# One exponential over two key steps, and both softmax row sums inverted on ScalarE

## The chip, the cores and the metric

The kernel runs as one program on the 8 cores of a Trainium2 chip. A core has TensorE (PE: matmuls, with their weight loads as PEld), VectorE (DVE), ScalarE (ACT: activation functions), GpSimd (POOL) and SyncE (SP), which run side by side and wait for each other through semaphores. The metric is the device time of the slowest core in microseconds (us).

## The reference

One transformer layer: attention with rotary positions over 4 sequences of 4096 tokens, width 1024, 16 heads of 64, and after it a feed-forward part of width 4096 with quantized weights and activations. Only the attention's middle is touched by the change:

```python
B, S, D = x.shape
H = N_HEADS
hd = D // H
...
scores = jnp.einsum('bhqd,bhkd->bhqk', q, k) / math.sqrt(hd)
attn = jax.nn.softmax(scores, axis=-1)
ctx = jnp.einsum('bhqk,bhkd->bhqd', attn, v)
ctx = ctx.transpose(0, 2, 1, 3).reshape(B, S, D)
return ctx @ Wo.T
```

## The kernel before

Each core takes one half of one sequence's queries (TQ = 2048) against all S = 4096 keys. The program is a row of stages with a barrier between them: statistics of the layer norm, then V, K and Q, then the attention (from about 550 to 1804 us), then the output projection with the first pass over w2, its quantization, and the feed-forward matmuls. Every engine's instructions stand in an order written out by hand, and each engine executes its own in that order; a `wait_ge` holds back all that stands behind it on the same engine.

The attention works on two heads at a time, since 2 x 64 channels fill the 128 partitions. There are NP = 8 head pairs (m) by NTBQ = 4 groups of 512 queries (qh), so NBLK = 32 blocks, and each block has NTT = 32 steps j over 128 keys. A step on the three engines:

- TensorE: two score matmuls (L657, L662), one for each head, into the two 512-column halves of `ps2_S[it % 2]`, a PSUM tile of 128x1024; they use different halves of the array's rows, so they run together. `ps2_S` has two buffers, and step `it` waits until `it` has been reached by aEX, which counts one more than the exponentials done, so for exponential `it - 2`.
- ScalarE: one exponential of 128x1024 (L687) from `ps2_S` to `Et[it % 4]` in bf16, with a bias for each head pair. It waits for pSC (the scores) and for pAV, so that the buffer of `Et` is free.
- TensorE again, three steps later: two context matmuls (L622, L628), which add `Et` times V to `ps2_cA` and `ps2_cB`. V has 65 columns for each head, of which the last is ones, so row 64 of each result is the sum of the exponentials.

After the last step of a block the context matmuls of its last three steps are done. Then the two sums are inverted. For head A this is done by ScalarE (L693, L695: logarithm, then exponential of its negative, on one row of 512). For head B it is done by VectorE (L753, L755: reciprocal and a cast to bf16). TensorE spreads each inverse over 64 partitions (`rl_mm_a`, L639, behind the next block's scores of step 1; `rl_mm_b`, L646, behind those of step 2), both into `ps2_rl`. VectorE copies it (L758, L765) and multiplies the context by it (L760, L767), and then raises vEV, for which the next block's context matmul of step 0 waits. That matmul stands behind the scores of step 3 on TensorE. Beside this VectorE works on chunks of the weights w1 (two or three a block), which GpSimd loads.

The wait and the order that carry the steps on TensorE:

```python
if it >= 2:
    e.wait_ge(SM["aEX"], it)
e.matmul(ps2_S[it % 2][:, 0:512], ...
...
if j >= 3:
    do_av(j - 3)
```

PSUM is full in this stage: two score tiles of 128x1024 take four banks, `ps2_cA`, `ps2_cB`, `ps2_rl` and `ps2_m` the other four.

## Time and profile before

| | |
|---|---|
| Median of the runs | 2873.31 us (2 runs, 2871.39 to 2875.23) |
| The profiled execution | 2855.01 us |
| Its span on the slowest core (core 7) | 2853.4 us (cores 2840.5 to 2853.4) |
| Mean granted TensorE clock of the cores | 0.849 to 0.854 |
| PE, DVE, ACT, POOL busy | 2227.4, 1188.2, 1566.0, 181.5 us |

The profile is of one execution, on its slowest core. Busy times are a sum over instructions that lie beside each other on different engines. Matmuls are pipelined: a matmul's duration is longer than the time until the next can start, so the distances of their starts tell more than their durations. The granted clock is a share of TensorE's full 2.4 GHz, and 0.50 is 1.2 GHz. In the timeline a square bracket says how long the engine had been idle before the instruction, and what it had waited for; "issue" is no wait that the profile shows.

### The profile page before, as it was taken

Reading aid. Unit: us, or ns where it says so; the run is one execution under the profiler, and the core shown is the slowest. Engines: PE = TensorE matmul, PEld = TensorE weight load, DVE = VectorE, ACT = ScalarE, POOL = GpSimd, SP = SyncE. Lnnn points to the kernel's source line nnn. Section 1 sums busy time; section 2 is a strip of 40 time slices with the busy share of each in tenths; the row PEclk is TensorE's granted clock in tenths of the full one; section 3 lists DMA queues with packets and bytes.
Section 4 is the critical chain, followed back from the end, with each engine's and each line's share of the span. In section 5 each row is a group of like instructions: output and inputs, shape, how many; then the busy total and the mean of one; then the engine's idle time right before and its main releaser. Section 6 shows DMA issues by size and latency. Waiting matters only on the chain.

```text
span 2853.4 us, 33181 instructions; the slowest of 8 cores (2840.5 to 2853.4 us)
## 1 busy us (share of the span) xinstructions
PE 2227.4 (78%) x8940; PEld 758.9 (27%) x8940; DVE 1188.2 (42%) x2005; ACT 1566.0 (55%) x2075; POOL 181.5 (6%) x345
## 2 busy tenths in 40 slices
PE   4779999788888888888888888553047988889887
PEld 1223333222222222222222222121013433334333
DVE  2334445322122222113332331387536666666664
ACT  3301112488988888888888888311414434434332
POOL 4211111000000000000000000111200000000000
PEclk9699999888988889988899888776557888888888
DMA  9632223301011110101111110475600000000000
GB/s 156 96 60 60 60 59 76 95 23 45 30 30 52 30 45 23 52 1 59 37 59 45 45 31 1 112 234 184 199 31 1 30 30 16 30 16 30 30 16 23
DMA packets 72194, 160.57 MB, mean 56 GB/s; under 512 B 8144, under 2 KB 41040, under 8 KB 70736
## 3 DMA queue, kind: packets, MB, share of 16 engines
q0 software_dynamic: 48544, 104.90, 16.0%
q1 hardware_dynamic: 23472, 53.55, 5.2%
q8 instruction: 80, 1.31, 0.2%
q14 instruction: 98, 0.80, 0.1%
HBM read 158.42 MB, written 29.36 MB: 66 GB/s over the span
## 4 chain that ended last, share of the span: by engine, by line
PE 40%; ACT 24%; DVE 17%; issue 10%; DMA 6%; DVEq 1%; ACTq 1%; POOL 0%; POOLq 0%; SPq 0%
ACT Et L687 24%; PE ps_b L1271 9%; PE ps_b L1319 8%; PE ps_k L405 6%; PE ps_v L380 4%; DVE rl_lnB L753 4%; PE ps_tr L1304 3%; PE ps_cA L622 2%; DMA xb<-x_fm 2%; PE ps_S L657 2%; DMA w2st<-w2T 2%; PE ps_cB L628 2%; DVE wtmp L880 1%; DVE q1fm L1154 1%; PE ps_k L412 1%
## 5 line engine op out<-in xcount | busy, mean ns | idle before, releaser
L687 ACT ACTIVATE Et<-ps_S,negG 128x1024 bf16<-128x1024 f32 x1024 | 1050.2, 1180 | 135.0 <-PE ps_S L662 127.9
L622 PE MATMUL ps_cA<-Et,V_sb 128*65 128x512 bf16 x1024 | 436.5, 426 | 46.9 <-DVEq L770 40.2
L657 PE MATMUL ps_S<-Qp,Kp 64*128 64x512 bf16 x1024 | 407.8, 403 | 78.4 <-ACT Et L687 28.5
L662 PE MATMUL ps_S<-Qp,Kp 64*128 64x512 bf16 x1024 | 418.6, 414 | 0.0
L628 PE MATMUL ps_cB<-Et,V_sb 128*65 128x512 bf16 x1024 | 412.9, 403 | 0.0
L753 DVE RECIPROCAL rl_lnB<-ps_cB 1x512 f32<-1x512 f32 x32 | 107.3, 3352 | 707.7 <-PE ps_cB L628 707.5
L1271 PE MATMUL ps_b<-w1q,q1fm 128*128 128x512 bf16 x1024 | 259.0, 419 | 1.2 <-DVEq L1156 1.1
L657 PEld LDWEIGHTS ps_S<-Qp,Kp 64*128 64x128 bf16 x1024 | 93.6, 94 | 552.8 <-issue 552.8
L1319 PE MATMUL ps_b<-w2q,q2fm 128*128 128x512 bf16 x1024 | 226.2, 382 | 2.0 <-DVEq L1186 2.0
L493 ACT ACTIVATE ksq<-krot 128x512 bf16<-128x512 bf16 x96 | 60.6, 631 | 293.9 <-DVEq L461 293.9
L622 PEld LDWEIGHTS ps_cA<-Et,V_sb 128*65 128x65 bf16 x1024 | 113.3, 111 | 303.0 <-issue 296.3
L1366 ACT ACTIVATE q2fm<-ps_tr 128x128 bf16<-128x128 bf16 x256 | 71.2, 278 | 193.5 <-PE ps_tr L1304 193.0
L1304 PE MATMUL ps_tr<-eye_b,h_scb 128*128 128x128 bf16 x512 | 114.7, 251 | 77.7 <-DVEq L1229 51.4
L1271 PEld LDWEIGHTS ps_b<-w1q,q1fm 128*128 128x128 bf16 x1024 | 106.7, 106 | 148.2 <-issue 53.5
L981 PE MATMUL ps_y<-wo_b,ctx_fm 128*128 128x512 bf16 x256 | 82.0, 493 | 71.2 <-DVEq L865 49.3
L1319 PEld LDWEIGHTS ps_b<-w2q,q2fm 128*128 128x128 bf16 x1024 | 100.8, 98 | 124.7 <-issue 5.5
L1164 DVE SCALAR_TENSOR_TENSOR hb<-ps_b,c1o_t,b_bc 128x512 f32<-128x512 f32 x128 | 96.1, 751 | 86.7 <-PE ps_b L1271 68.2
L380 PE MATMUL ps_v<-wv_b,xr 128*128 128x512 bf16 x512 | 118.0, 384 | 12.2 <-DMA xr<-x_fm 12.2
L405 PE MATMUL ps_k<-xr,wk_b 128*128 128x512 bf16 x512 | 121.6, 380 | 0.0
L628 PEld LDWEIGHTS ps_cB<-Et,V_sb 128*65 128x65 bf16 x1024 | 118.7, 116 | 6.6
L597 POOL DMA_DIRECT2D w1st_<-w1T x64 | 33.8, 528 | 1164.4 <-DVEq L713 632.1
L1190 DVE TENSOR_REDUCE mx<-h_sc 128x1 f32<-128x512 f32 x128 | 87.8, 686 | 23.4 <-issue 18.2
(193 smaller groups left out, 2154.6 us busy)
## 6 DMA issues: line engine op xcount, KB each, us to landing
w1st_<-w1T POOLq DMA_DIRECT2D x64, 512.0 KB, 4.1
w2st<-w2T POOLq DMA_DIRECT2D x64, 512.0 KB, 4.6
xb<-x_fm POOLq DMA_DIRECT2D x64, 128.0 KB, 10.5
xr<-x_fm POOLq DMA_DIRECT2D x64, 128.0 KB, 4.7
kscr<-krot SPq DMA_DIRECT2D x64, 128.0 KB, 1.9
Kp<-kscr SPq DMA_DIRECT2D x8, 1024.0 KB, 4.9
xq<-x_tmq SPq DMA_DIRECT2D x16, 512.0 KB, 6.6
y1scr<-y1r SPq DMA_DIRECT2D x16, 512.0 KB, 5.7
```

The lines of the kernel that those rows point to most:

```text
L380: e.matmul(ps1_v[j % 2][:, h * 512:(h + 1) * 512], xr[bi % 2][:, c * 512 + t4 * 128: c * 512 + t4 * 128 + 128], wv_b[:, c * 1024 + h * 512 ...
L405: mm = e.matmul(ps1_k[idx % 2][:], wb[:, c * 1024 + mdo * 128:c * 1024 + mdo * 128 + 128], xr[bi % 2][:, c * 512:(c + 1) * 512], start=(c ...
L622: e.matmul(ps2_cA[:], V_sb[:, jj * VBLK + (2 * m) * VW: jj * VBLK + (2 * m) * VW + VW], Et[itp % 4][:, 0:512], start=(jj == 0), stop=(jj = ...
L628: e.matmul(ps2_cB[:], V_sb[:, jj * VBLK + (2 * m + 1) * VW: jj * VBLK + (2 * m + 1) * VW + VW], Et[itp % 4][:, 512:1024], start=(jj == 0), ...
L657: e.matmul(ps2_S[it % 2][:, 0:512], Kp[m % 2][0:64, j * 128:(j + 1) * 128], Qp[m % 2][0:64, qh * 512:(qh + 1) * 512], start=True, stop=Tru ...
L662: e.matmul(ps2_S[it % 2][:, 512:1024], Kp[m % 2][64:128, j * 128:(j + 1) * 128], Qp[m % 2][64:128, qh * 512:(qh + 1) * 512], start=True, s ...
L687: e.activation(Et[it % 4][:], ps2_S[it % 2][:], AF.Exp, bias=negG[:, m:m + 1], scale=1.0).then_inc(SM["aEX"], 1)
L753: e.reciprocal(rl_lnB.ap(), ps2_cB[64:65, :])
L1164: e.scalar_tensor_tensor(hb[g % 2][:], ps4_b1[fc % 2][:], c1o_t[:, t:t + 1], b1_bc[:, fc * 512:(fc + 1) * 512], ALU.mult, ALU.add)
L1271: last = e.matmul(ps4_b1[fc % 2][:], q1fm[:, c * 128:(c + 1) * 128], w1q[:, c * FF + fc * 512:c * FF + (fc + 1) * 512], start=(c == 0), st ...
L1304: e.transpose(ps4_tr[g % 3][:], h_scb2[k % 2][:, (i % 8) * 128: (i % 8 + 1) * 128], eye_b[:]).then_inc(SM["pTE"], 1)
L1319: last = e.matmul(ps4_b2[:, h2 * 512:(h2 + 1) * 512], q2fm[:, fc * 128:(fc + 1) * 128], w2q[:, fc * 1024 + h2 * 512: fc * 1024 + (h2 + 1) ...
```

## The change

The two score tiles become one PSUM tile `ps2_S2` of 128x2048 (the same four banks), of which an even step writes the left half and an odd step the right one. `Et` becomes two buffers of 2048 columns in place of four of 1024. ScalarE does one exponential for each pair of steps, over 2048 columns, and adds 2 to aEX. It waits for both steps' scores. TensorE waits for aEX ahead of the scores of an even step only, and then for `it + 1`, that is for all earlier exponentials. The context matmuls of the last three steps wait for the exponential of their pair. At a block's end ScalarE inverts both sums, one after the other, with the same four kinds of instruction for each; VectorE's reciprocal and cast and their semaphore are gone, and vRC counts both rows.

```diff
--- before.py
+++ after.py
@@ -69,7 +69,7 @@
             "aRC0", "pBC", "vBC",
             "dX1a", "dX1b", "pXF", "pV", "vVE", "pK", "vKR", "aKS",
             "dSPa", "dSPb", "pN", "vNF",
-            "dKQa", "dKQb", "pSC", "aEX", "pAV", "vRC", "vRCB", "pB2", "vRL", "vEV",
+            "dKQa", "dKQb", "pSC", "aEX", "pAV", "vRC", "pB2", "vRL", "vEV",
             "dW1a", "dW1b", "vW1", "pMS", "vMS",
             "dWO", "dWOb", "vCVo", "dXQa", "dXQb", "pY", "vY1", "dY1a", "dY1b",
             "dW2a", "dW2b", "dW2c", "vW2", "aW2",
@@ -522,16 +522,15 @@
         st2 = ExitStack()
         Kp = [mk(st2, f"Kp{i}", [128, S], BF16) for i in range(2)]
         Qp = [mk(st2, f"Qp{i}", [128, TQ], BF16) for i in range(2)]
-        Et = [mk(st2, f"Et{i}", [128, 1024], BF16) for i in range(4)]
+        Et = [mk(st2, f"Et{i}", [128, 2048], BF16) for i in range(2)]
         rlA = mk(st2, "rlA", [1, 512], BF16)
         rlB = mk(st2, "rlB", [1, 512], BF16)
         rl_ln = mk(st2, "rl_ln", [1, 512])
-        rl_lnB = mk(st2, "rl_lnB", [1, 512])
         rlbc = mk(st2, "rlbc", [64, 512])
         w1st_ = mk(st2, "w1st_", [128, 1024])
         w1st = [w1st_, w1st_]
 
-        ps2_S = [mkp(st2, f"ps2_S{i}", [128, 1024]) for i in range(2)]
+        ps2_S2 = mkp(st2, "ps2_S2", [128, 2048])
         ps2_cA = mkp(st2, "ps2_cA", [VW, 512])
         ps2_cB = mkp(st2, "ps2_cB", [VW, 512])
         ps2_rl = mkp(st2, "ps2_rl", [64, 512])
@@ -619,21 +618,22 @@
                         itp = it_of(m, qh, jj)
                         if jj == 0 and blk >= 1:
                             e.wait_ge(SM["vEV"], blk)
+                        eoff = (itp % 2) * 1024
                         e.matmul(ps2_cA[:],
                                  V_sb[:, jj * VBLK + (2 * m) * VW:
                                       jj * VBLK + (2 * m) * VW + VW],
-                                 Et[itp % 4][:, 0:512],
+                                 Et[(itp // 2) % 2][:, eoff:eoff + 512],
                                  start=(jj == 0), stop=(jj == NTT - 1),
                                  skip_group_check=True)
                         e.matmul(ps2_cB[:],
                                  V_sb[:, jj * VBLK + (2 * m + 1) * VW:
                                       jj * VBLK + (2 * m + 1) * VW + VW],
-                                 Et[itp % 4][:, 512:1024],
+                                 Et[(itp // 2) % 2][:, eoff + 512:eoff + 1024],
                                  start=(jj == 0), stop=(jj == NTT - 1),
                                  skip_group_check=True).then_inc(SM["pAV"], 1)
 
                     def rl_mm_a(pblk):
-                        e.wait_ge(SM["vRC"], pblk + 1)
+                        e.wait_ge(SM["vRC"], 2 * pblk + 1)
                         if pblk >= 1:
                             e.wait_ge(SM["vRL"], 2 * pblk)
                         e.matmul(ps2_rl[:], ones_b1.ap()[0:1, 0:64], rlA.ap(),
@@ -641,7 +641,7 @@
                                  skip_group_check=True).then_inc(SM["pB2"], 1)
 
                     def rl_mm_b(pblk):
-                        e.wait_ge(SM["vRCB"], pblk + 1)
+                        e.wait_ge(SM["vRC"], 2 * pblk + 2)
                         e.wait_ge(SM["vRL"], 2 * pblk + 1)
                         e.matmul(ps2_rl[:], ones_b1.ap()[0:1, 0:64], rlB.ap(),
                                  start=True, stop=True,
@@ -649,17 +649,18 @@
 
                     for j in range(NTT):
                         it = it_of(m, qh, j)
+                        soff = (it % 2) * 1024
                         if qh == 0 and j == 0:
                             e.wait_ge(SM["dKQa" if m % 2 == 0 else "dKQb"],
                                       32 * (m // 2 + 1))
-                        if it >= 2:
-                            e.wait_ge(SM["aEX"], it)
-                        e.matmul(ps2_S[it % 2][:, 0:512],
+                        if it % 2 == 0 and it >= 2:
+                            e.wait_ge(SM["aEX"], it + 1)
+                        e.matmul(ps2_S2[:, soff:soff + 512],
                                  Kp[m % 2][0:64, j * 128:(j + 1) * 128],
                                  Qp[m % 2][0:64, qh * 512:(qh + 1) * 512],
                                  start=True, stop=True, tile_position=(0, 0),
                                  skip_group_check=True)
-                        e.matmul(ps2_S[it % 2][:, 512:1024],
+                        e.matmul(ps2_S2[:, soff + 512:soff + 1024],
                                  Kp[m % 2][64:128, j * 128:(j + 1) * 128],
                                  Qp[m % 2][64:128, qh * 512:(qh + 1) * 512],
                                  start=True, stop=True, tile_position=(64, 0),
@@ -671,7 +672,8 @@
                         if blk >= 1 and j == 2:
                             rl_mm_b(blk - 1)
                     for jj in (NTT - 3, NTT - 2, NTT - 1):
-                        e.wait_ge(SM["aEX"], it_of(m, qh, jj) + 2)
+                        e.wait_ge(SM["aEX"],
+                                  2 * (it_of(m, qh, jj) // 2) + 3)
                         do_av(jj)
             rl_mm_a(NBLK - 1)
             rl_mm_b(NBLK - 1)
@@ -679,20 +681,25 @@
         @block.scalar
         def _(e):
             e.wait_ge(SM["vMS"], 3)
-            for it in range(NIT):
+            for k in range(NIT // 2):
+                it = 2 * k
                 m = it // (NTBQ * NTT)
-                e.wait_ge(SM["pSC"], it + 1)
-                if it >= 4:
-                    e.wait_ge(SM["pAV"], it - 3)
-                e.activation(Et[it % 4][:], ps2_S[it % 2][:], AF.Exp,
+                e.wait_ge(SM["pSC"], it + 2)
+                if k >= 2:
+                    e.wait_ge(SM["pAV"], it - 2)
+                e.activation(Et[k % 2][:], ps2_S2[:], AF.Exp,
                              bias=negG[:, m:m + 1],
-                             scale=1.0).then_inc(SM["aEX"], 1)
-                if it % NTT == NTT - 1:
-                    blk = it // NTT
+                             scale=1.0).then_inc(SM["aEX"], 2)
+                if (it + 1) % NTT == NTT - 1:
+                    blk = (it + 1) // NTT
                     e.wait_ge(SM["pAV"], NTT * (blk + 1))
                     e.activation(rl_ln.ap(), ps2_cA[64:65, :], AF.Ln)
                     e.drain()
                     e.activation(rlA.ap(), rl_ln.ap(), AF.Exp, scale=-1.0)
+                    e.drain().then_inc(SM["vRC"], 1)
+                    e.activation(rl_ln.ap(), ps2_cB[64:65, :], AF.Ln)
+                    e.drain()
+                    e.activation(rlB.ap(), rl_ln.ap(), AF.Exp, scale=-1.0)
                     e.drain().then_inc(SM["vRC"], 1)
 
         @block.vector
@@ -749,11 +756,6 @@
                     e.drain()
                     e.reciprocal(inva1[:], ps2_m[:, 1:2])
                     e.drain().then_inc(SM["vMS"], 1)
-                e.wait_ge(SM["pAV"], NTT * (blk + 1))
-                e.reciprocal(rl_lnB.ap(), ps2_cB[64:65, :])
-                e.drain()
-                e.tensor_copy(rlB.ap(), rl_lnB.ap())
-                e.drain().then_inc(SM["vRCB"], 1)
                 e.wait_ge(SM["pB2"], 2 * blk + 1)
                 e.tensor_copy(rlbc[:], ps2_rl[:])
                 e.drain().then_inc(SM["vRL"], 1)
```

## Rows read from the trace of the kernel before

**Rows 1.** Head line of the page.
```profile
span 2853.4 us, 33181 instructions; the slowest of 8 cores (2840.5 to 2853.4 us)
```

**Rows 2.** Windows: us, PE, PEld, DVE, ACT, POOL busy (x), PEclk, DMA share, GB/s.
```profile
700.00:900.00 200.00, 166.28 (x666) 44.85 (x666) 47.23 (x51) 173.49 (x175) 5.28 (x10) 0.90 0.14 43
```

**Rows 3.** L753's own view: duration min/median/max in ns, first and last start.
```profile
L753 DVE RECIPROCAL rl_lnB<-ps_cB x32: 3351/3352/3352, 585.7 to 1803.5; 1x512 f32<-1x512 f32 x32
```

**Rows 4.** Timeline inside a block: start, duration, engine, line.
```profile
917.56 11.21 ACT L687 ACTIVATE Et<-ps_S,negG 128x1024 bf16<-128x1024 f32 x11
...
919.86 0.39 PE L662 MATMUL ps_S<-Qp,Kp 64*128 64x512 bf16 x1
...
920.17 0.41 PE L622 MATMUL ps_cA<-Et,V_sb 128*65 128x512 bf16 x1
...
920.42 0.38 PE L628 MATMUL ps_cB<-Et,V_sb 128*65 128x512 bf16 x1
```

**Rows 5.** Timeline at a block's end.
```profile
927.54 10.29 ACT L687 ACTIVATE Et<-ps_S,negG 128x1024 bf16<-128x1024 f32 x10
...
937.97 0.38 PE L622 MATMUL ps_cA<-Et,V_sb 128*65 128x512 bf16 x1 [0.21 <-ACT Et L687]
...
938.19 0.38 PE L628 MATMUL ps_cB<-Et,V_sb 128*65 128x512 bf16 x1
...
938.50 0.39 PE L657 MATMUL ps_S<-Qp,Kp 64*128 64x512 bf16 x1
...
938.66 0.59 ACT L693 ACTIVATE rl_ln<-ps_cA 1x512 f32<-1x512 f32 x1 [0.83 <-PE ps_cB L628]
...
940.17 2.12 ACT L687 ACTIVATE Et<-ps_S,negG 128x1024 bf16<-128x1024 f32 x2 [0.21 <-issue]
```

**Rows 6.** Timeline some microseconds after a block's end.
```profile
907.37 0.60 PE L657 MATMUL ps_S<-Qp,Kp 64*128 64x512 bf16 x1
...
907.91 0.64 PE L622 MATMUL ps_cA<-Et,V_sb 128*65 128x512 bf16 x1
...
908.14 1.12 ACT L687 ACTIVATE Et<-ps_S,negG 128x1024 bf16<-128x1024 f32 x1 [1.75 <-PE ps_S L662]
908.34 0.63 PE L628 MATMUL ps_cB<-Et,V_sb 128*65 128x512 bf16 x1
...
908.90 0.60 PE L657 MATMUL ps_S<-Qp,Kp 64*128 64x512 bf16 x1
```

**Rows 7.** Timeline at the start of that block, PE with its waits.
```profile
900.63 0.37 PE L639 MATMUL ps_rl<-rlA,ones_b 1*64 1x512 bf16 x1 [1.13 <-ACTq L696]
...
901.83 0.58 PE L657 MATMUL ps_S<-Qp,Kp 64*128 64x512 bf16 x1 [0.83 <-ACT Et L687]
...
903.97 0.60 PE L646 MATMUL ps_rl<-rlB,ones_b 1*64 1x512 bf16 x1 [1.53 <-DVEq L759]
...
904.50 0.60 PE L657 MATMUL ps_S<-Qp,Kp 64*128 64x512 bf16 x1
...
906.40 0.61 PE L622 MATMUL ps_cA<-Et,V_sb 128*65 128x512 bf16 x1 [1.29 <-DVEq L770]
```

**Rows 8.** Groups by line and shape: count, busy us, mean ns, idle before.
```profile
L189 ACT ACTIVATE s2r_f<-s2r_f,epsv 1x512 f32<-1x512 f32 x8 | 5.8, 722 | 9.0 <-DVEq L262 7.9 <-issue 1.1
...
L1344 ACT ACTIVATE scr<-scr,epsv 128x1 f32<-128x1 f32 x16 | 4.8, 297 | 0.2
```

**Rows 9.** Windows at a block's end and after it; the clock is PEclk.
```profile
898.00:902.00 4.00, 1.84 (x10) 0.49 (x9) 2.92 (x1) 2.88 (x5) 0.00 (x0) 0.98 0.01 2
902.00:908.00 6.00, 3.18 (x10) 0.61 (x9) 4.96 (x8) 2.83 (x3) 0.00 (x0) 0.50 0.01 3
908.00:912.00 4.00, 4.00 (x12) 0.71 (x12) 0.00 (x0) 3.03 (x3) 0.53 (x1) 0.50 0.45 131
912.00:914.00 2.00, 2.00 (x11) 0.57 (x10) 1.35 (x2) 1.76 (x3) 0.00 (x0) 0.98 0.00 0
```

**Rows 10.** Window in the output projection.
```profile
1860.00:1960.00 100.00, 58.62 (x175) 20.79 (x173) 85.33 (x99) 15.95 (x44) 11.61 (x22) 0.77 0.69 226
```

## Prediction

> **What bounds the kernel now.** I read the page first, then the stage table, then the timeline of one block of the attention, and last the granted clock around it. The span is 2853.4 us [rows 1]. In 200 us inside the attention ACT, which does nothing there but the exponentials of L687 and two rows a block, is busy 173 and PE 166 [rows 2]: both are near their limit. The attention is 32 blocks (8 head pairs by 4 groups of 512 queries); the reciprocal at L753 runs once in each, first at 585.7 and last at 1803.5 us [rows 3], so a block takes (1803.5 - 585.7) / 31 = 39.28 us, and all 32 take 1257 us. A block is 32 steps j: a step is one pair of score matmuls, one exponential of 128x1024 and one pair of context matmuls.
>
> In the undisturbed part of a block eleven exponentials take 11.21 us without a gap, 1.02 us each [rows 4]. The score tile has two halves, so PE fills one while ACT reads the other, and PE's chain of about 0.86 us for a step (below) is hidden behind ACT. That cover is what the change is about. At a block's end ACT waits for the last context matmul, then does a logarithm and an exponential of one row, and PE waits on that, on the next exponential and on DVE's work on the other row (pauses of 1.13, 0.83 and 1.53 us [rows 7]). There the clock falls from 1.00 to 0.50 (2.4 to 1.2 GHz), and it comes back only after PE has been busy 4.00 of 4.00 us [rows 9]. Until then PE is the slower one, with 908.90 - 907.37 = 1.53 us for a step [rows 6].
>
> **What the change does to a pair of steps.** Two 128x1024 exponentials become one of 128x2048, and both score tiles become one tile of 2048. PE may write step 2k only when exponential k-1 has ended (the wait for aEX at `it + 1`), and exponential k starts only when both score pairs are written (pSC at `it + 2`). So the two are serial, and between two exponentials lie, in PE's program order: scores of step 2k, context of step 2k-3, scores of step 2k+1. Only the context of step 2k-2 still lies beside the exponential. The wait for pAV at `it - 2` is met before the second scores are issued, and costs nothing while this order holds.
>
> The exponential of 2048: no row shows one. An activation with a bias vector took 297 ns at one column and 722 at 512 [rows 8], so (722 - 297) / 511 = 0.83 ns a column. With 1.12 us for an exponential of 1024 that stands alone [rows 6], it gives 1.12 + 1024 x 0.83 ns = 1.97 us. The other bound is one whole period more, 1.12 + 1.02 = 2.14 us [rows 4, 6]. I take 1.97, since it is a slope measured on the same engine, and keep 2.14 for the range. Before, a pair cost 2.04 us; so merging saves at best 0.07 us here, because the old ones overlapped already.
>
> The PE chain at the full clock: 0.14 us from the end of an exponential (927.54 + 10.29 = 937.83) to a matmul at 937.97 [rows 5]; scores to context 0.31 (919.86 to 920.17) and the first to the second context matmul 0.25 [rows 4]; context to scores 0.31 (938.19 to 938.50) [rows 5]; the last scores 0.39 [rows 4]; and to the exponential 0.17 (907.37 + 0.60 = 907.97, to 908.14 [rows 6]). Sum 1.57 us, and the pair takes 1.97 + 1.57 = 3.54 us.
>
> The same at half clock [rows 6]: 0.14 as before, scores to context 0.54 (907.37 to 907.91), context to context 0.43, context to scores 0.56, scores 0.60, and 0.17. Sum 2.44, the pair 4.41 us.
>
> **What it does to a block.** From the first exponential of a block to the last one there are 15 periods. One of them, the first, has scores, the broadcast matmul of rlB (L646) and scores between: at half clock 0.14 + 0.54 + 0.53 (903.97 to 904.50 [rows 7]) + 0.60 + 0.17 = 1.98, so 3.95; at full clock, with 0.31 for both steps, 3.29. The other 14 are 61.7 or 49.6 us. The last exponential (1.97) is followed by 0.14 and four context matmuls, for which ACT waits: 3 x 0.43 + 0.6 = 1.90 [rows 6], or 3 x 0.22 + 0.38 = 1.04 [rows 5]. Then come the logarithm and the exponential of one row: from the end of the context matmul at 938.57 to 940.17, 1.60 us [rows 5]. The change takes DVE's reciprocal (3.35 us [rows 3]) away and puts a second such pair on ACT, 940.17 - 938.66 = 1.51 us, so 3.11 us. These lie on the path, since the next block's first exponential is queued behind them. DVE's shorter work is worth nothing now: the context of step 0, which waits for vEV, starts at rlB's matmul plus 906.40 - 903.97 = 2.43 us [rows 7], while exponential 1 ends 0.53 + 0.60 + 0.17 + 1.97 = 3.27 us after that matmul. If that cover went, step 4's scores would be late by the difference.
>
> Sum of a block at half clock: 3.95 + 61.7 + 1.97 + 0.14 + 1.90 + 3.11 = 72.8 us. At full clock: 3.29 + 49.6 + 1.97 + 0.14 + 1.04 + 3.11 = 59.2 us. Against 39.28, that is 32 x 33.5 = 1072 us more, or 32 x 19.9 = 637 us more. DMA, the weight passes on DVE (two or three chunks a block) and POOL get longer blocks to hide in; the other stages are not touched.
>
> **Which clock.** At full clock PE would be busy in one burst of about 1.8 us in every 3.54 (51%); at half clock in one of about 3.1 in 4.41 (71%), then idle 1.3. The rows show the full clock lost after 1.84 of 4.00 us busy (46%), with no pause longer than 1.53 us; half clock kept with 3.18 of 6.00 (53%), and given up after 4.00 of 4.00 [rows 7, 9]. The first burst is near the case that fell, and the second lies between the two others, but is broken by a pause, so I expect half clock for most of a block. At its end the bursts join (contexts of four steps, then two scores), which may give the full clock for a little. I take a tenth of the time at full clock: a block of 1 / (0.1 / 59.2 + 0.9 / 72.8) = 71.1 us, or 32 x 31.8 = 1018 us more. The profiled execution took 2855.0 us (its span is 2853.4), the median of the runs is 2873.3, 18 more. So 2855 + 1018 + 18 = 3891, say 3890 us.
>
> **The rivals.**
> - *A mixed clock.* In the output projection PE is busy in bursts too, 59 of 100 us, and gets a mean of 0.77, both levels in turn [rows 10]. At 0.77 the full level holds 54% of the time: 1 / (0.54 / 59.2 + 0.46 / 72.8) = 64.8 us a block, 817 us more, 3690 us. Against it: the bursts there are longer, sixteen matmuls at a time. The Trainium skill (TensorE: Matmul & The Clock Gate, "A second HAM failure mode: psum-queue depth-cycling") tells of short idle times between groups that make the clock go up and down; by that this rival is the right one.
> - *The full clock throughout.* PE's pauses would be 1.3 to 1.7 us, and nothing shows such pauses one after the other at a share of 51%. Then 2855 + 637 + 18 = 3510 us. Against it: the clock fell at 46% amid pauses of the same length [rows 7, 9]. The same page of the Trainium skill, TensorE: Matmul & The Clock Gate ("Why this matters for your kernels") asks for no long gaps between bursts, and by that rule alone the clock would stay up; the trace disagrees, since no pause ahead of the fall was longer than 1.53 us. Its section "HAM oscillation" adds that double-buffering PSUM gave one kernel no further gain; the row with 1.02 us for a step, ACT without a gap, speaks against that here, where the second buffer is what hides PE.
> - *Not slower.* One mechanism could give it: the exposed chain is small, and the block's end, shortened by DVE's 3.35 us, decides. A block has 32 x 1.02 = 32.6 us of exponentials, so its end and the slow clock cost 6.7 us now. To come out even, the exposed chain would have to be under (6.7 + 16 x 0.07) / 16 = 0.49 us in a pair, even if everything at the end vanished. With no exposed chain at all the time would be 2873 - 32 x 7.8 = 2623 us. Two score pairs of 0.39 us with their two semaphores are already more than 0.49, so only a write of the scores while ACT still reads could do it, which the wait forbids.
>
> **How the numbers follow.** Half clock for the most part 64%, 3890 us (with the exponential at 2.14 instead of 1.97, 16 x 32 x 0.17 = 87 more, 3977; with no full clock at all 3945). Mixed clock 22%, 3690. Full clock 11%, 3510. Not slower 2%, something else 1%. The range goes from 3640, a little under the mixed case, to 3990, and leaves out the last three and the edges of the first two, some 18%. Two per cent, 57 us, is about what a measurement of this kernel can tell from no change: slower 0.97, within 0.01, faster 0.02.
>
> **What would show it.** In the profile after: 512 exponentials of 128x2048 at about 1.97 us, each with idle time of 1.5 (full) to 2.4 us (half clock) before it, put down to the scores' second matmul; PE's scores in every second step waiting for the exponential; a granted clock of 0.5 to 0.6 in the attention; blocks of 71 us; a chain of waits that changes between ACT and PE; four one-row activations at a block's end, and DVE with 107 us less. A clock over 0.9 would show the clock step wrong; exponentials of 2.1 us the slope; idle time of 0.5 us the reading of the waits.

## The result, and the profile after

The changed kernel takes 3746.26 us (median of 11 runs, 3738.7 to 3806.51), the kernel before 2869.05 us beside it. The ratio is 1.3066, with a 95% interval of 1.3032 to 1.31: 877 us slower. Some executions are slower, with a lower granted clock on the cores of a die, and the ratios and the times of the experiments below leave them out. The forecast was 3890 us with a range from 3640 to 3990, so the direction came as forecast and the size within the range, 144 us below the point.

First the page of the changed kernel: its span, busy times, the granted clock in 40 slices, the chain by line, and the two groups with the longest idle time before them (idle time of the engine, and what ended it, behind the last bar).

```profile
span 3772.4 us, 31104 instructions; the slowest of 8 cores (3724.6 to 3772.4 us)
...
PE 2544.2 (67%) x8940; PEld 784.2 (21%) x8940; DVE 1068.0 (28%) x1941; ACT 1560.3 (41%) x1627; POOL 180.3 (5%) x345
...
PEclk7789996767766676677667666666677568888888
...
ACT Et L690 25%; PE ps_S L658 12%; PE ps_cA L622 7%; PE ps_b L1273 6%; PE ps_b L1321 6%; PE ps_cB L628 5%; PE ps_k L405 5%; PE ps_v L380 3%; DMA xb<-x_fm 2%; PE ps_tr L1306 2%; DMA w2st<-w2T 1%; DVE wtmp L882 1%; PE ps_k L412 1%; DVE q1fm L1156 1%; PE ps_n L421 1%
...
L690 ACT ACTIVATE Et<-ps_S,negG 128x2048 bf16<-128x2048 f32 x512 | 1007.1, 1967 | 1001.0 <-PE ps_S L663 994.5
L658 PE MATMUL ps_S<-Qp,Kp 64*128 64x512 bf16 x1024 | 508.6, 502 | 711.1 <-ACT Et L690 709.4
```

The exponential is now the instruction of 128x2048, 512 of them at 1967 ns. ScalarE does about as much work in it as before (1007 us), but it has stood idle for 1001 us before it, waiting for the scores; and TensorE has stood idle for 711 us before the scores, waiting for the exponential. Before, ACT was busy 173 of 200 us of the attention [rows 2]. The chain changes between the two engines. From the first exponential to the last the attention went from 1250 us (551.6 to 1801.4) to 2141 us (580.4 to 2721.5), 891 us more; so nearly all of the 919 us between the two profiled spans is there. (The slowest core of this one profile reached its attention 29 us later than that of before; cores 0 and 7 did not.)

One period at half clock, in the timeline (start, duration, engine, line):

```profile
1300.48 1.97 ACT L690 ACTIVATE Et<-ps_S,negG 128x2048 bf16<-128x2048 f32 x1 [2.44 <-PE ps_S L663]
...
1302.59 0.58 PE L658 MATMUL ps_S<-Qp,Kp 64*128 64x512 bf16 x1 [1.27 <-ACT Et L690]
...
1303.13 0.63 PE L622 MATMUL ps_cA<-Et,V_sb 128*65 128x512 bf16 x1
...
1303.56 0.63 PE L628 MATMUL ps_cB<-Et,V_sb 128*65 128x512 bf16 x1
...
1304.12 0.60 PE L658 MATMUL ps_S<-Qp,Kp 64*128 64x512 bf16 x1
...
1304.89 1.97 ACT L690 ACTIVATE Et<-ps_S,negG 128x2048 bf16<-128x2048 f32 x1 [2.44 <-PE ps_S L663]
```

Exponential to exponential is 1304.89 - 1300.48 = 4.41 us: 1.97 for the instruction, 0.14 to the scores at 1302.59, then 0.54, 0.43 and 0.56 to the second scores at 1304.12, and 0.77 to the next exponential. TensorE's own pause is 1.27 us. The same period at full clock:

```profile
1335.78 1.97 ACT L690 ACTIVATE Et<-ps_S,negG 128x2048 bf16<-128x2048 f32 x1 [1.57 <-PE ps_S L663]
...
1337.89 0.37 PE L658 MATMUL ps_S<-Qp,Kp 64*128 64x512 bf16 x1 [1.72 <-ACT Et L690]
...
1338.76 0.39 PE L658 MATMUL ps_S<-Qp,Kp 64*128 64x512 bf16 x1
...
1339.31 1.97 ACT L690 ACTIVATE Et<-ps_S,negG 128x2048 bf16<-128x2048 f32 x1 [1.57 <-PE ps_S L663]
```

Here it is 1339.31 - 1335.78 = 3.53 us. And the end of a block, the last context matmuls and the four one-row activations (two of the four are shown):

```profile
1311.41 0.61 PE L622 MATMUL ps_cA<-Et,V_sb 128*65 128x512 bf16 x1 [0.42 <-ACT Et L690]
...
1312.55 0.38 PE L628 MATMUL ps_cB<-Et,V_sb 128*65 128x512 bf16 x1
...
1313.03 0.59 ACT L696 ACTIVATE rl_ln<-ps_cA 1x512 f32<-1x512 f32 x1 [1.76 <-PE ps_cB L628]
...
1314.42 0.59 ACT L700 ACTIVATE rl_ln<-ps_cB 1x512 f32<-1x512 f32 x1
...
1315.92 1.97 ACT L690 ACTIVATE Et<-ps_S,negG 128x2048 bf16<-128x2048 f32 x1 [0.21 <-issue]
```

The last context matmul ends at 1312.93 and the next block's exponential starts at 1315.92, 2.99 us later. How long a block is comes from the copy at L760, which runs once in each (durations, first and last start):

```profile
L760 DVE COPY rlbc<-ps_rl x32: 682/683/683, 646.5 to 2727.0; 64x512 f32<-64x512 f32 x32
```

(2727.0 - 646.5) / 31 = 67.1 us, against 39.28 before [rows 3]. What is left is the clock. Windows of the changed kernel, with the columns in the first line:

```profile
core 4: us, PE busy (x) PEld busy (x) DVE busy (x) ACT busy (x) POOL busy (x), PEclk, DMA share, GB/s
1322.00:1328.00 6.00, 4.72 (x15) 0.96 (x14) 1.03 (x3) 1.97 (x1) 0.53 (x1) 0.50 0.27 87
...
1330.00:1346.00 16.00, 8.03 (x36) 2.27 (x36) 0.00 (x0) 8.54 (x5) 0.00 (x0) 1.00 0.11 34
...
1348.00:1372.00 24.00, 16.86 (x44) 3.37 (x44) 0.00 (x0) 10.46 (x6) 0.00 (x0) 0.50 0.00 0
640.00:1600.00 960.00, 597.78 (x1868) 135.51 (x1866) 82.41 (x120) 487.52 (x290) 15.83 (x30) 0.69 0.07 22
```

Over 960 us of the attention the granted clock is 0.69 in the mean (0.68 over all of it). It comes in long pieces: 16 us at 1.00 with TensorE busy half of the time, then 24 us at 0.50.

### The profile page after: what moved, and what is told of

Its sections match the earlier page's. It is cut to its first block, busy times and chain, and to the rows that moved or that the text cites. A ratio compares the mean times of both kernels' runs of the same rounds, so it can differ in the third digit from the quotient of the medians.

```text
span 3772.4 us, 31104 instructions; the slowest of 8 cores (3724.6 to 3772.4 us)
## 1 busy us (share of the span) xinstructions
PE 2544.2 (67%) x8940; PEld 784.2 (21%) x8940; DVE 1068.0 (28%) x1941; ACT 1560.3 (41%) x1627; POOL 180.3 (5%) x345
## 4 chain that ended last, share of the span: by engine, by line
PE 50%; ACT 28%; DVE 9%; issue 6%; DMA 5%; DVEq 1%; ACTq 1%; POOL 0%; POOLq 0%; SPq 0%
ACT Et L690 25%; PE ps_S L658 12%; PE ps_cA L622 7%; PE ps_b L1273 6%; PE ps_b L1321 6%; PE ps_cB L628 5%; PE ps_k L405 5%; PE ps_v L380 3%; DMA xb<-x_fm 2%; PE ps_tr L1306 2%; DMA w2st<-w2T 1%; DVE wtmp L882 1%; PE ps_k L412 1%; DVE q1fm L1156 1%; PE ps_n L421 1%
## 5 line engine op out<-in xcount | busy, mean ns | idle before, releaser
L690 ACT ACTIVATE Et<-ps_S,negG 128x2048 bf16<-128x2048 f32 x512 | 1007.1, 1967 | 1001.0 <-PE ps_S L663 994.5
L658 PE MATMUL ps_S<-Qp,Kp 64*128 64x512 bf16 x1024 | 508.6, 502 | 711.1 <-ACT Et L690 709.4
L622 PE MATMUL ps_cA<-Et,V_sb 128*65 128x512 bf16 x1024 | 552.1, 539 | 59.3 <-DVEq L772 38.0
L628 PE MATMUL ps_cB<-Et,V_sb 128*65 128x512 bf16 x1024 | 541.6, 529 | 0.0
L663 PE MATMUL ps_S<-Qp,Kp 64*128 64x512 bf16 x1024 | 517.7, 511 | 0.0
L760 DVE COPY rlbc<-ps_rl 64x512 f32<-64x512 f32 x32 | 21.9, 683 | 1616.5 <-PE ps_rl L639 1616.5
L658 PEld LDWEIGHTS ps_S<-Qp,Kp 64*128 64x128 bf16 x1024 | 97.2, 97 | 1346.5 <-issue 1346.4
L622 PEld LDWEIGHTS ps_cA<-Et,V_sb 128*65 128x65 bf16 x1024 | 126.4, 123 | 423.5 <-issue 421.1
L628 PEld LDWEIGHTS ps_cB<-Et,V_sb 128*65 128x65 bf16 x1024 | 143.1, 140 | 12.4 <-issue 10.0
L380 PE MATMUL ps_v<-wv_b,xr 128*128 128x512 bf16 x512 | 128.8, 410 | 14.4 <-DMA xr<-x_fm 14.4
L405 PE MATMUL ps_k<-xr,wk_b 128*128 128x512 bf16 x512 | 133.6, 408 | 0.0
L663 PEld LDWEIGHTS ps_S<-Qp,Kp 64*128 64x128 bf16 x1024 | 96.8, 97 | 0.0
```

The costliest lines, as they stand in the source:

```text
L380: e.matmul(ps1_v[j % 2][:, h * 512:(h + 1) * 512], xr[bi % 2][:, c * 512 + t4 * 128: c * 512 + t4 * 128 + 128], wv_b[:, c * 1024 + h * 512 ...
L405: mm = e.matmul(ps1_k[idx % 2][:], wb[:, c * 1024 + mdo * 128:c * 1024 + mdo * 128 + 128], xr[bi % 2][:, c * 512:(c + 1) * 512], start=(c ...
L622: e.matmul(ps2_cA[:], V_sb[:, jj * VBLK + (2 * m) * VW: jj * VBLK + (2 * m) * VW + VW], Et[(itp // 2) % 2][:, eoff:eoff + 512], start=(jj ...
L628: e.matmul(ps2_cB[:], V_sb[:, jj * VBLK + (2 * m + 1) * VW: jj * VBLK + (2 * m + 1) * VW + VW], Et[(itp // 2) % 2][:, eoff + 512:eoff + 1024],
L658: e.matmul(ps2_S2[:, soff:soff + 512], Kp[m % 2][0:64, j * 128:(j + 1) * 128], Qp[m % 2][0:64, qh * 512:(qh + 1) * 512], start=True, stop= ...
L663: e.matmul(ps2_S2[:, soff + 512:soff + 1024], Kp[m % 2][64:128, j * 128:(j + 1) * 128], Qp[m % 2][64:128, qh * 512:(qh + 1) * 512], start= ...
```

## The experiments

All of them stand beside runs of the kernel before on the same chip; ratios are to those. A difference in us to the changed kernel is one of medians taken on different chips, so it is good to some 10 us.

### One part alone: both rows on ScalarE

```diff
+                    e.activation(rl_ln.ap(), ps2_cB[64:65, :], AF.Ln)
+                    e.drain()
+                    e.activation(rlB.ap(), rl_ln.ap(), AF.Exp, scale=-1.0)
+                    e.drain().then_inc(SM["vRC"], 1)
...
-                e.wait_ge(SM["pAV"], NTT * (blk + 1))
-                e.reciprocal(rl_lnB.ap(), ps2_cB[64:65, :])
...
```

> One part of the change alone, on the kernel before: both row sums inverted on ScalarE, the steps with two score tiles as they were. Theory (the serial chain of the single score tile is the cause): ScalarE gives up 1.51 us more at each block's end, but there it waits anyway for the context matmul of step 0; the broadcast of row B can start at 4.9 us after the last context matmul instead of 5.0, so 32 blocks change by 0 to -10 us: 2860 us, between 2830 and 2890. Rival (the rows at the block's end cost ScalarE's full time): 32 x 1.51 = 48 us more, 2917 us.

Measured: 0.9939 of before, interval 0.9902 to 0.9975, so 17 us less, a little more than the 0 to 10 us that were expected. This part of the change is a small gain by itself and not 48 us lost. ScalarE's 1.5 us fall into a stretch where it would wait anyway: in this run's trace it waits 1.69 us once behind the first four exponentials of a block (at 912.53), where before it waited 1.56 us (at 905.27) and 1.75 us (at 908.14 [rows 6]).

### The other way round: row B back on VectorE in the changed kernel

```diff
-                    e.activation(rl_ln.ap(), ps2_cB[64:65, :], AF.Ln)
-                    e.drain()
-                    e.activation(rlB.ap(), rl_ln.ap(), AF.Exp, scale=-1.0)
-                    e.drain().then_inc(SM["vRC"], 1)
...
+                e.wait_ge(SM["pAV"], NTT * (blk + 1))
+                e.reciprocal(rl_lnB.ap(), ps2_cB[64:65, :])
+                e.drain()
+                e.tensor_copy(rlB.ap(), rl_lnB.ap())
...
```

> The changed kernel with that part undone: row B back on VectorE (reciprocal and cast), single score tile and merged exponential kept. Theory: exponential 0 of a block starts 1.51 us earlier, but then the broadcast of row B waits for VectorE, so that exponential 1 starts only 0.65 us earlier: 32 x 0.65 = 21 us less, 3725 us. Rival (the block's end is where the time went): several hundred us less, under 3400.

Measured: 3723.06 us (3718.28 to 3737.02), ratio 1.2976, interval 1.291 to 1.3042. The medians are 23 us apart, where 21 were expected, but the intervals of the two ratios overlap, so the size is only indicated. What is certain is that the rows are not where 877 us went. In the changed kernel ScalarE is on the path at a block's start, and by the medians the same edit that gained 17 us before costs some 20 us now.

### The merged instruction split in two

```diff
-                e.activation(Et[k % 2][:], ps2_S2[:], AF.Exp,
...
-                             scale=1.0).then_inc(SM["aEX"], 2)
+                for h in range(2):
+                    e.activation(Et[k % 2][:, h * 1024:(h + 1) * 1024],
+                                 ps2_S2[:, h * 1024:(h + 1) * 1024], AF.Exp,
...
+                                 scale=1.0).then_inc(SM["aEX"], 1)
```

> The changed kernel with the exponential of 2048 columns split into two of 1024, same tiles, same waits for the pair. Theory (the waits make PE and ACT serial, the merging is a small saving): a pair's ScalarE time goes from 1.97 to 1.12 + 1.02 = 2.14 us, 512 x 0.17 = 87 us more, 3833 us. Rival (the long exponential over four banks is itself the slow part): less time than the changed kernel, toward 3300.

Measured: 3961.08 us (3954.62 to 3973.08), ratio 1.3818, interval 1.3717 to 1.392: 215 us over the changed kernel, where 87 were expected. The timeline, and the window of the same 960 us (busy times and instructions of PE, PEld, DVE, ACT and POOL, then the clock):

```profile
1302.35 2.12 ACT L691 ACTIVATE Et<-ps_S,negG 128x1024 bf16<-128x1024 f32 x2 [2.01 <-PE ps_S L663]
...
1304.61 0.58 PE L658 MATMUL ps_S<-Qp,Kp 64*128 64x512 bf16 x1 [0.16 <-ACT Et L691]
...
1306.91 2.12 ACT L691 ACTIVATE Et<-ps_S,negG 128x1024 bf16<-128x1024 f32 x2 [2.44 <-PE ps_S L663]
```

```profile
640.00:1600.00 960.00, 640.72 (x1663) 131.24 (x1661) 67.25 (x98) 465.93 (x462) 12.66 (x24) 0.52 0.06 18
```

The two instructions take 2.12 us and the period at half clock is 1306.91 - 1302.35 = 4.56 us, 0.15 more than 4.41, or 77 us over 512 pairs. That is the theory's term. The rest goes with the clock, which falls from a mean of 0.69 to 0.52 (over all of the attention from 0.68 to 0.55): with TensorE's pause at 1.43 us and not 1.27 it gets the full clock seldom. The forecast of 87 us had left the clock where it was. So the long instruction is not the slow part; it is worth 0.15 us a pair, and by the clock more than that. The rival falls.

### The clock by itself: matmuls of no use in TensorE's pauses

```diff
+                        for _i in range(n):
+                            e.matmul(ps2_m[:, 8:512], V_sb[:, 0:128],
...
+                            if j % 2 == 1:
+                                filler(3)
                         if blk >= 1 and j == 1:
+                            filler(4)
                             rl_mm_a(blk - 1)
+                            filler(12)
```

> The changed kernel with matmuls of no use put where TensorE waits: three of 504 columns after each pair's context matmuls, sixteen around the broadcast at a block's start (none in blocks 16 and 17). Their result is not read. Theory: they lie beside the exponential and lengthen nothing at full clock (0.7 us in a pause of 1.7), and with them the granted clock stays above 0.95, so a pair takes 3.54 us and a block 59.2: 2869 + 637 = 3506 us. Rival (the clock of the changed kernel's 0.68 costs little, or the clock falls for another reason): 3740 us or more.

Measured: 3533.7 us (3532.65 and 3534.84), ratio 1.2309, interval 1.2221 to 1.2397. The timeline (ScalarE's exponentials, the three fillers as one row, the next scores) and the window:

```profile
1300.23 1.97 ACT L703 ACTIVATE Et<-ps_S,negG 128x2048 bf16<-128x2048 f32 x1 [1.57 <-PE ps_S L672]
...
1300.46 0.80 PE L639 MATMUL ps_m<-V_sb 128*128 128x504 bf16 x3
...
1302.34 0.37 PE L667 MATMUL ps_S<-Qp,Kp 64*128 64x512 bf16 x1 [1.08 <-ACT Et L703]
...
1303.76 1.97 ACT L703 ACTIVATE Et<-ps_S,negG 128x2048 bf16<-128x2048 f32 x1 [1.57 <-PE ps_S L672]
```

```profile
640.00:1600.00 960.00, 682.36 (x2938) 217.57 (x2938) 85.67 (x128) 536.90 (x318) 15.83 (x30) 0.96 0.07 23
```

The period is 1303.76 - 1300.23 = 3.53 us, as at full clock in the changed kernel, with 0.80 us of fillers in TensorE's pause. The clock is 0.96, and the work added makes the kernel some 210 us faster. So at least that much of the 877 us is the clock. The time is 28 us above the expectation, which took no half clock at all: at 0.96 the half level holds 8% of the time, and by the two block lengths of the prediction that is 0.9 us a block, 29 us.

And a small dose, one filler in a pair and none at a block's start (the edit against the kernel with fillers; its window of the same stretch stands below):

```diff
-                                filler(3)
+                                filler(1)
...
-                            filler(4)
...
-                            filler(12)
```

> The changed kernel with one matmul of no use (504 columns, 0.22 us at full clock) behind each pair's context matmuls, none at a block's start. Its result is not read. Theory (the clock is a cost of its own, set by how much TensorE does in a period): the granted clock in the attention lies between the changed kernel's 0.68 and the 0.95 of the one with three fillers, and the time follows the two block lengths 59.2 us (full) and 72.8 us (half): at 0.80 a block of 64.0 us and 3660 us in all. Rival (only a full pause counts, and one matmul changes nothing): 0.68 and 3746 us.

```profile
640.00:1600.00 960.00, 568.16 (x2252) 157.42 (x2250) 87.84 (x128) 528.79 (x313) 16.88 (x32) 0.89 0.08 24
```

Measured: 3621.76 us (3597.09 to 3638.25), ratio 1.2668, interval 1.2625 to 1.2711. One matmul of 0.22 us in each period lifts the clock to 0.89 (0.87 over all of the attention), more than the 0.80 expected, and takes about 120 us off. The rival falls. With none, one and three fillers in a period the clock is 0.69, 0.89 and 0.96: how much of the time has the full level goes by degrees here.

### The chain by itself: both scores first

```diff
-                        if j >= 3:
-                            do_av(j - 3)
...
+                        if j % 2 == 1 and j >= 3:
+                            do_av(j - 3)
+                            do_av(j - 2)
```

(The broadcast of row B goes behind the scores of step 3, and the loop at a block's end has only its last two steps left.)

> The changed kernel with another order on TensorE: the scores of both steps of a pair one right after the other, then the context of the pair before (so that all context work lies beside the exponential). Single tile, merged exponential and all waits kept. Theory (the time is the chain between two exponentials): the chain falls from 1.57 to 0.14 + 0.22 + 0.39 + 0.17 = 0.92 us at full clock and from 2.44 to 0.14 + 0.43 + 0.60 + 0.17 = 1.34 at half, a block to 49.6 or 56.8 us; with some 60% of the time at full clock 52.3 us, so 2869 + 32 x 13.0 = 3286 us, between 3200 and 3430. Rival (what costs is the merged exponential or the coarser waits at a block's end, not the order in between): 3700 us.

Measured: 3264.26 us (3259.11 to 3269.73), ratio 1.1397, interval 1.1373 to 1.1422. The timeline and the window:

```profile
1301.62 0.37 PE L658 MATMUL ps_S<-Qp,Kp 64*128 64x512 bf16 x1 [1.28 <-ACT Et L691]
...
1301.83 0.37 PE L658 MATMUL ps_S<-Qp,Kp 64*128 64x512 bf16 x1
...
1302.16 0.41 PE L622 MATMUL ps_cA<-Et,V_sb 128*65 128x512 bf16 x1
...
1302.38 1.97 ACT L691 ACTIVATE Et<-ps_S,negG 128x2048 bf16<-128x2048 f32 x1 [0.91 <-PE ps_S L663]
...
1305.25 1.97 ACT L691 ACTIVATE Et<-ps_S,negG 128x2048 bf16<-128x2048 f32 x1 [0.90 <-PE ps_S L663]
```

```profile
640.00:1600.00 960.00, 530.11 (x2394) 159.26 (x2394) 102.46 (x152) 625.33 (x370) 17.93 (x34) 0.91 0.09 27
```

Tile, instruction and waits are those of the changed kernel, and only TensorE's order is other: 482 us less. The period is 1305.25 - 1302.38 = 2.87 us at full clock (2.89 expected), since two score pairs 0.21 us apart are all that lies between exponentials. This shows the cause: what costs is what TensorE does between the end of one exponential and the start of the next. Of the 482 us, (3.53 - 2.87) x 512 = 338 us is the shorter chain at full clock; the rest comes with the clock, which is 0.91 here.

### Taking the other loss away: the block's end in the kernel before

```diff
-                        if blk >= 1 and j == 1:
+                        if blk >= 1 and j == 10:
                             rl_mm_a(blk - 1)
...
                 e.wait_ge(SM["pAV"], NTT * (blk + 1))
...
+                e.tensor_copy(cvA[:], ps2_cA[:])
+                e.drain().then_inc(SM["vEVA"], 1)
+                e.tensor_copy(cvB[:], ps2_cB[:])
+                e.drain().then_inc(SM["vEV"], 1)
+                e.reciprocal(rl_ln.ap(), cvA[64:65, :])
...
```

> The kernel before (two score tiles, exponentials of 1024) with its block's end taken off the path: VectorE copies both context tiles with their sums to SBUF at once (two copies of 65x512) and raises vEV, inverts both sums itself from the copy, and the broadcasts stand at steps 10 and 16 of the next block; ScalarE does exponentials only. Theory (in the kernel before only the block's end and the half clock behind it cost more than ScalarE's 1.006 us for a step): a block is 32 x 1.006 and 1.2 us at its end, 33.4 in place of 39.3 us, 32 x 5.9 = 189 us less: 2680 us, with the granted clock at 1.0 through the attention. Rival (TensorE's 93% busy share is the bound, or VectorE's two reciprocals of 3.35 us make it the bound): 2820 us or more.

Measured: 2718.85 us (2706.32 to 2737.94), ratio 0.9498, interval 0.9452 to 0.9545. A gain of 5%, where 6.6% was expected. ScalarE's timeline around a block's end:

```profile
1000.60 4.14 ACT L687 ACTIVATE Et<-ps_S,negG 128x1024 bf16<-128x1024 f32 x4 [1.22 <-PE ps_S L662]
1005.16 1.11 ACT L687 ACTIVATE Et<-ps_S,negG 128x1024 bf16<-128x1024 f32 x1 [0.42 <-PE ps_S L662]
1006.51 27.30 ACT L687 ACTIVATE Et<-ps_S,negG 128x1024 bf16<-128x1024 f32 x27 [0.24 <-PE ps_S L662]
1035.03 15.18 ACT L687 ACTIVATE Et<-ps_S,negG 128x1024 bf16<-128x1024 f32 x15 [1.22 <-PE ps_S L662]
```

The granted clock is 0.95 over 640 to 1600 us. 27 exponentials in a row take 27.30 us, and at a block's end ScalarE waits 1.22 us and then 0.42 and 0.24. So VectorE's two reciprocals and TensorE's share do not bound it. A block takes 1101.3 / 32 = 34.4 us (the first exponential starts at 555.1, the last at 1656.4 us), 1.0 more than expected; the waits of 0.42 and 0.24 us and a period of 1.01 us, which make most of it, were not in the sum, nor was a clock under 1.0. The edit has several parts (the copies, both inversions on VectorE, the later broadcasts), and they were not run one by one.

The next edit, against this one:

```diff
-                        if j >= 3:
-                            do_av(j - 3)
-                        if blk >= 1 and j == 10:
+                        if it >= 3:
+                            do_av(it - 3)
+                        if blk >= 1 and j == 13:
                             rl_mm_a(blk - 1)
...
```

> The same, and the steps run on across blocks: the context matmuls stay three steps behind the scores over a block's end too, and the first context matmul of each head waits for its own copy. Theory: ScalarE's gap of 1.2 us at a block's end goes, but the context of step 0 waits for the copies (0.68 us each), so some 0.9 us come back: 32 x 0.3 = 10 us less than the one above, 2670 us. Rival (the copies are hidden): 32 x 1.2 = 38 us less, 2642 us.

This one (context matmuls three steps behind over the block's end too) came out at 2725.28 us, ratio 0.9527, interval 0.9501 to 0.9552: no gain over the one above. The pause had moved from ScalarE's wait to the context matmul of step 0, which waited up to 7.1 us for the copy, 51.6 us in 27 waits.

The next edit, against the one just above, puts more of the old block's context ahead of the copies:

```diff
-                        if it >= 3:
+                        if it >= 3 and not (blk >= 1 and j == 2):
                             do_av(it - 3)
+                        if blk >= 1 and j == 1:
+                            do_av(it - 2)
```

> The run-on kernel with another order around a block's start: the context of the old block's steps 29 behind the new block's scores 0, of steps 30 and 31 behind scores 1, none behind scores 2, so that both copies are done when the context of step 0 is due behind scores 3. Theory: neither ScalarE's gap of 1.2 us nor the wait for the copies is left, 32 x 1.2 = 38 us less than the evacuating kernel's 2719: 2680 us, granted clock 1.0 through a block. Rival (TensorE cannot do two context pairs in one step beside the exponential, and falls behind for good): 2715 us or more.

Measured: 2705.5 us (2702.99 to 2733.38), ratio 0.9499, interval 0.946 to 0.9539. That is no gain over 0.9498, as the rival has it, but not for its reason. In the first half ScalarE ran 80 exponentials without a gap, over two block ends. In the second half it did not (VectorE's rows, then ScalarE's):

```profile
1308.07 0.68 DVE L770 TENSOR_TENSOR ctx_fm<-cvB,ps_rl 64x512 bf16<-64x512 f32 x1 [5.35 <-PE ps_rl L649]
...
1316.47 0.75 DVE L723 TENSOR_SCALAR w1st_<-w1st_,inva 128x1024 f32<-128x1024 f32 x1 [4.87 <-DMA w1st_<-w1T]
...
1323.51 0.75 DVE L723 TENSOR_SCALAR w1st_<-w1st_,inva 128x1024 f32<-128x1024 f32 x1 [4.74 <-DMA w1st_<-w1T]
...
1325.99 0.69 DVE L752 COPY cvA<-ps_cA 65x512 f32<-65x512 f32 x1 [0.19 <-issue]
```

```profile
1294.38 30.43 ACT L693 ACTIVATE Et<-ps_S,negG 128x1024 bf16<-128x1024 f32 x30 [0.42 <-PE ps_S L665]
1328.95 1.11 ACT L693 ACTIVATE Et<-ps_S,negG 128x1024 bf16<-128x1024 f32 x1 [4.15 <-PE ps_S L665]
```

VectorE begins its chunks of w1 only after the last multiplication at 1308.07, waits 4.87 and 4.74 us for loads, and comes to the copy at 1325.99; ScalarE waits 4.15 us for that. A new wait had taken the place of the old one: VectorE's place in its own order. The last edit, against this kernel:

```diff
-                        if blk >= 1 and j == 13:
+                        if blk >= 1 and j == 10:
...
-                        if blk >= 1 and j == 19:
+                        if blk >= 1 and j == 13:
...
                     pass2_chunk()
                     pass2_chunk()
-                    pass2_chunk()
+                    if blk % 3 == 0:
+                        pass2_chunk()
```

> The catch-up kernel, whose first half ran without a gap on ScalarE while in its second half ScalarE stood still some 4 to 7.6 us at most blocks' starts: there VectorE was late with the copy, since it did three chunks of w1 a block (7 us each with the wait for the load) and began them only behind the broadcast of step 19. Edit: broadcasts at steps 10 and 13, and two chunks a block from block 18 on, a third in every third block. Theory: most of the eleven pauses go, some 40 us less: 2680 us. Rival (something else holds the second half): 2715 us or more.

Measured: 2659.94 us (2651.66 to 2662.65), ratio 0.9285, interval 0.9266 to 0.9304, 20 us under the expectation.

```profile
span 2660.3 us, 33087 instructions; the slowest of 8 cores (2636.3 to 2660.3 us)
...
L693 ACT ACTIVATE Et<-ps_S,negG 128x1024 bf16<-128x1024 f32 x1024 | 1038.5, 1159 | 3.7 <-PE ps_S L665 1.5
```

ScalarE stands idle 3.7 us in all before its 1024 exponentials. This is the fastest version found, 7.2% under the kernel before and 29% under the changed one, with two score tiles and small exponentials. A merged exponential with the cover kept, two tiles of 2048 columns, was not tried: PSUM has no room for it.

## Why the prediction was right

**The reading of the waits** held: the period at half clock was put at 4.41 us and is 4.41; at full clock 3.54, and it is 3.53. The exponential of 2048 columns was put at 1.97 us from the slope between one and 512 columns [rows 8], and takes 1967 ns; the other bound, 2.14, was wrong. The block's end was put at 3.11 us and takes 2.99, because ScalarE's second logarithm starts 0.10 us after the exponential before it and not 0.21. VectorE has 120 us less to do (the reciprocals' 107 and the casts), and nothing came of it, as said. The Trainium skill (TensorE: Matmul & The Clock Gate, "HAM oscillation") tells of one kernel to which a second PSUM buffer gave no further gain. That does not carry over: without the second buffer TensorE's work is so exposed here that its mere order moved the time by 482 us.

**The size was off by one term, the share of full clock.** The prediction took a tenth of the time and named a clock of 0.5 to 0.6 and blocks of 71 us as its signs; a mean of 0.69 is 38%, and a block took 67.1 us. By the prediction's own lengths 1 / (0.38 / 59.2 + 0.62 / 72.8) = 67.0 us a block, where 67.1 was measured. 31.8 us a block became 27.8, and 32 x 4.0 = 128 us is nearly all of the 144 by which the forecast was too high. The step that failed is the one from the two bursts to "half clock for most of a block" and a tenth at full: the second burst was held too weak for a rise because it is broken by a pause, and the first was said to be near the case that fell [rows 9]. But a rise came without 4 us of unbroken work: in the 6 us before one, the changed kernel's TensorE was busy 4.72. And the fall came less soon: 16 us at 1.00 were held at a busy share of 50%, with pauses of 1.72 us, where 46% had gone with a fall before. With one such case on each side the rows gave no ground for a figure as low as a tenth. One reading was loose besides: the pause of 1.53 us [rows 7] ended at 903.97 us and lies behind the fall, since the clock is 0.98 up to 902 us [rows 9]; ahead of the fall the longest was 1.13 us. So the tenth was a guess, and that the range held owes to its lower end, which had been carried down to the rival with the mixed clock: 3746 us is nearer to that rival's 3690 than to 3890. What makes the clock rise or fall at just one place of a block no run here shows.

**The rivals.** The mixed clock had 22% and was the truer picture of the mechanism: both levels in turn, only nearer to half (0.69) than its 0.77. The Trainium skill (TensorE: Matmul & The Clock Gate, "A second HAM failure mode: psum-queue depth-cycling") says that short idle times between groups make the clock alternate. The trace agrees, with 16 us at 1.00 and 24 us at 0.50. The full clock throughout did not happen: the fall behind 1346 us came in the middle of a block with pauses of 1.72 us. The Trainium skill (TensorE: Matmul & The Clock Gate, "Why this matters for your kernels") advises against long idle gaps between bursts. By this trace that is not enough. The opposite case needed an exposed chain under 0.49 us; it was 1.57 to 2.44. Even the order with both scores first, at 0.90, stayed 14% slower than before.

**The split of the 877 us**, from the runs: the fillers give back some 210 us at a clock of 0.96, and by the two block lengths all of it at the full level would be (67.1 - 59.2) x 32 = 253 us; the parts of the block's end are some 20 us either way; the rest, over 600 us, is the chain that the single score tile leaves open, of which the reordering took back 338 us (482 with the clock that it brought). The merging itself gained 0.15 us a pair, about 77 us, against two separate instructions in the same serial kernel; against the overlapped ones of before it gained 2.04 - 1.97 = 0.07, about 36 us.

## What to carry to other kernels

Before two instructions are merged to save their fixed cost, ask what the second buffer was hiding: here a gain of 0.07 us a pair was bought with a chain of 1.6 to 2.4 us. If one buffer is all there is, put between the consumer's end and its next start only what it waits for; that order was worth 482 us, with the clock that came with it. And where an accumulator in PSUM is held through slow work, copy it out first and see that the copying engine comes to the copy in time; that, with the inversions moved to VectorE and the broadcasts later, gave 7%.

## What the runs showed of the hardware that was not expected

- The granted clock is not told by TensorE's busy share. In the same 960 us (640 to 1600) the share and the clock were 67% and 0.52 (two exponentials), 62% and 0.69 (changed), 59% and 0.89 (one filler), 55% and 0.91 (scores first), 71% and 0.96 (three fillers). At half clock matmuls last longer, so the share is high because the clock is low. The number of matmuls in that window puts them in order: 1663, 1868, 2252, 2394, 2938. That is a finding of these five kernels, whose matmuls have nearly one size, and partly the clock's effect and not only its cause. It is no rule: the kernel before has 3188 matmuls in that window, more than all five, a busy share of 83% and a clock of 0.89, with the full level lost at block ends [rows 9]; without such an end (the last version above, 3842 matmuls, 93%) the clock is 1.00.
- One useless matmul of 0.22 us in each period of 3.5 to 4.4 us made a kernel 3% faster, and three of them with sixteen at a block's start 6%.
- Back to back, exponentials of 1024 columns start every 1.02 us although one alone takes 1.12; one of 2048 takes 1.967, so merging saves next to nothing where they already run without a gap.
